# Joining the phases of a mixture-of-experts kernel: earlier input tiles, scatter sources on another queue, one stream for the last two phases, single-row adds

**Profile.** One profiled execution on the slowest core, in us unless ns is written; L12 is line 12 of the kernel. 1 busy time (PEld: TensorE's weight loads), 2 busy tenths in 40 slices (PEclk: granted clock), 3 DMA queues, 4 the chain that ended last, 5 costly groups with the idle time before them and its releaser, 6 DMA issues.

```text
span 1079.3 us, 19027 instructions
## 1 busy us (share of the span) xinstructions
PE 968.2 (90%) x5088; PEld 818.5 (76%) x5089; DVE 510.1 (47%) x1011; ACT 290.7 (27%) x590; POOL 423.8 (39%) x318
## 2 busy tenths in 40 slices
PE   5799999699649996799999999999999999968886
PEld 4575555366448995799999999999999999867785
DVE  5444444677646542333333333334333333237777
ACT  3341111133311221223232332333333233211121
POOL 0000000455004888354515563355555150066551
PEclk9899999899869999899999999999999999989999
DMA  5559970144444865434445445445544222187772
GB/s 178 188 188 397 392 269 1 60 162 159 172 123 155 272 241 202 156 94 165 160 167 171 163 160 175 165 160 172 168 160 168 86 81 78 49 209 221 212 206 97
DMA packets 116989, 183.55 MB, mean 170 GB/s; under 512 B 13408, under 2 KB 70752, under 8 KB 114016
## 3 DMA queue, kind: packets, MB, share of 16 engines
q1 hardware_dynamic: 102128, 99.57, 28.2%
q0 software_dynamic: 14832, 83.63, 22.5%
HBM read 111.85 MB, written 71.30 MB: 170 GB/s over the span
## 4 chain that ended last, share of the span: by engine, by line
PE 72%; DVE 11%; issue 6%; POOL 5%; DMA 3%; ACT 1%; SPq 1%; DVEq 0%; POOLq 0%; ACTq 0%
PE ps L728 10%; PE ps L730 10%; PE ps L729 10%; PE ps L745 6%; PE ps L747 5%; PE ps L746 5%; PE ps L682 5%; PE ps L595 5%; DVE res L1054 4%; POOL xslot_d L427 4%; PE ps L652 3%; PE ps L661 3%; PE ps L614 1%; PE ps L646 1%; PE ps L616 1%
## 5 line engine op out<-in xcount | busy, mean ns | idle before, releaser
L728 PE MATMUL ps<-whi,xhi 128*128 (+1 forms) x896 | 301.8, 337 | 39.7 <-DVE xlo L940 22.0
L730 PE MATMUL ps<-whi,xlo 128*128 (+1 forms) x896 | 291.3, 325 | 0.0
L729 PE MATMUL ps<-wlo,xhi 128*128 (+1 forms) x896 | 291.3, 325 | 0.0
L728 PEld LDWEIGHTS ps<-whi,xhi 128*128 128x128 f32 x896 | 171.1, 191 | 40.9 <-issue 32.7
L729 PEld LDWEIGHTS ps<-wlo,xhi 128*128 128x128 f32 x896 | 171.9, 192 | 0.0
L730 PEld LDWEIGHTS ps<-whi,xlo 128*128 128x128 f32 x896 | 170.6, 190 | 0.0
L946 DVE TENSOR_TENSOR hlo<-ps,hhi 128x384 fp32r<-128x384 f32 x112 | 62.5, 558 | 189.4 <-ACT hhi L572 189.0
L924 DVE TENSOR_TENSOR hx<-ps,sg 128x352 f32<-128x352 f32 x112 | 58.4, 522 | 193.8 <-ACT sg L558 193.8
L558 ACT ACTIVATE sg<-ps 128x352 f32<-128x352 f32 x112 | 52.1, 465 | 319.0 <-PE ps L730 319.0
L745 PE MATMUL ps<-whi,hhi 128*128 (+1 forms) x336 | 134.4, 400 | 3.8 <-DVE hlo L946 3.8
L747 PE MATMUL ps<-whi,hlo 128*128 (+1 forms) x336 | 133.1, 396 | 0.0
(11 more groups left out here) (145 smaller groups left out, 1205.0 us busy)
## 6 DMA issues: line engine op xcount, KB each, us to landing
raw<-wexp_in POOLq DMA_DIRECT2D x18, 2176.0 KB, 9.9
xslot_d<-zero SPq DMA_DIRECT2D x10, 2048.0 KB, 21.3
xg<-xslot_d SPq DMA_DIRECT2D x320, 64.0 KB
yslot_d<-ysb SPq DMA_DIRECT2D x80, 256.0 KB, 2.1
xg<-xn_d SPq DMA_DIRECT2D x128, 64.0 KB
head_in<-heads_in POOLq DMA_DIRECT2D x4, 1152.0 KB, 9.3
xq<-x_in SPq DMA_DIRECT2D x16, 256.0 KB, 2.8
gate_d<-gate_out SPq DMA_DIRECT2D x16, 256.0 KB, 2.0
```

Source lines behind the costliest of these rows:

```text
L728: pe.matmul(ps[:, 2 + m, 0:INTER], xh, wh, start=(k == 0), stop=False)
L729: pe.matmul(ps[:, 2 + m, 0:INTER], xh, wl, start=False, stop=False)
L730: mm = pe.matmul(ps[:, 2 + m, 0:INTER], xl, wh, start=False, stop=(k == KT - 1))
```

**Old kernel.**

| | before |
|---|---|
| median of 3 runs | 1083.69 us |
| profiled execution | 1080.87 us, span 1079.3 us |
| TensorE busy | 968.2 us (90%) |
| VectorE busy | 510.1 us (47%) |
| ScalarE busy | 290.7 us (27%) |
| GpSimd busy | 423.8 us (39%) |
| mean rate of DMA | 170 GB/s |

**Reference program.**

```python
x = x + xattn(layernorm(x), ctx, ctx, Wh, wg_w, wo_w, gamma, beta)   # x: (4, 512, 512) -> 2048 tokens
x = x + moe(layernorm(x), Wg, W1, W3, W2, Ws1, Ws3, Ws2)

def moe(xt, ...):                    # 16 experts of 352, top 4 of 2 groups, 2 shared experts
    scores = softmax(xt @ Wg.T)
    topi = top_k(masked_by_best_groups(scores), 4)
    h = silu(xt @ W1.T) * (xt @ W3.T)          # per expert
    y = sum over the 4 chosen experts of score * (h @ W2.T)
    z = silu(xt @ Ws1.T) * (xt @ Ws3.T) @ Ws2.T    # shared, 704 wide: two pieces of 352
    return y + z
```

**Change tried.** The first four input tiles of phase 0 are loaded inside the projection stage. SyncE, not GpSimd, loads the scatter sources, and scatter and gather read their indices straight from `sloti`, in unrolled code. The routed phase and the last shared phase are written as one `stream` on SyncE, ScalarE, TensorE and VectorE, so that tile 0 of the last phase follows tile 79 of the routed one without a drain. VectorE's first router steps move behind its first input tile. In the last phase VectorE adds the gathered rows one by one, five per tile, from the fourth tile on, in four places of the tile's work; the matmul result is added to `x1` on its own, and the output is stored from `x1`, not from `osb`.

```diff
+LAG, PACE = 3, 5
+def stream(eng, phases, aheads, ring, ramp=2):
+    most, least = max(aheads), min(aheads)
+    starts = [sum(ph[0] for ph in phases[:i]) for i in range(len(phases) + 1)]
+    def peeled(s):
+        for i, ahead in enumerate(aheads):
+            for p, (tiles, looped, fns, each_pass) in enumerate(phases):
+                t = s + ahead - starts[p]
+                if 0 <= t < tiles and fns[i]:
+                    fns[i](t, t % ring, t // ring)
...
 SyncE
-            pipeline(sp, NT, [(2, load_gate), (-1, store_xn), (1, load_x3)])
-            for p in range(2):
-                sp.wait_ge(xn_stored[p], 16 * (NT // 2))
-            sp.wait_ge(r_ready, NT)
+            def first_tiles(t, p, half):
+                if type(t) is int and t == NT - 2:
+                    sp.wait_ge(gated, XG)
+                    for r in range(XG):
+                        sp.wait_ge(xn_stored[r % 2], 16 * (r // 2 + 1))
+                        load_tile(0, xn_d)(r, r, 0)
+            pipeline(sp, NT, [(2, load_gate), (-1, store_xn), (1, load_x3), (0, first_tiles)])
...
+            def load_scat(t, r, turn):
+                if type(t) is not int or t >= XR:
+                    sp.wait_ge(scattered[r], 16 * TOPK * turn)
+                sp.dma_start(scat[:, r, :], rows(xn_d, t)).then_inc(scat_loaded[r], 16)
-            pipeline(sp, NT, [(XG, load_tile(0, xn_d))], ring=XG)
+            pipeline(sp, NT, [(XG, next_tile), (-2, load_scat)], ring=XG)
...
-            pipeline(sp, NR, [(XG, load_tile(NT, xslot_d)), (-1, store_y)], ring=XG)
-            pipeline(sp, NT, [(XG, load_tile(NT + NR, xn_d)), (-1, store_out)], ring=XG)
+            stream(sp, [(NR, True, (load_tile(NT, xslot_d), store_y, None), None),
+                        (NT, False, (load_tile(NT + NR, xn_d), None, store_out), None)], (XG, -1, -3), XG)
 GpSimd
-            pipeline(pool, NT, [(2, load_scat), (0, scatter)], ramp=XR, ring=XR)
+            for t in range(NT):
+                pool.wait_ge(scat_loaded[t % XR], 16 * (t // XR + 1))
+                for k in range(TOPK):
+                    pool.indirect_dma_start(
+                        out=xslot_d, out_offset=bass.IndirectOffsetOnAxis(ap=sloti[:, t * TOPK + k:t * TOPK + k + 1], axis=0),
+                        in_=scat[:, t % XR, :], in_offset=None).then_inc(scattered[t % XR], 16)
...
+            for t in range(NT):
+                if t >= GR:
+                    pool.wait_ge(comb, TOPK * (t - GR + 1))
+                for k in range(TOPK):
+                    pool.indirect_dma_start(
+                        out=gath[:, t % GR, k, :], out_offset=None, in_=yslot_d,
+                        in_offset=bass.IndirectOffsetOnAxis(ap=sloti[:, t * TOPK + k:t * TOPK + k + 1], axis=0)).then_inc(gathered[t % GR], 16)
 TensorE
-            phase(NT, NR, routed, load_words)
-            phase(NT + NR, NT, lambda t, place: (1, NW))
+            stream(pe, [(NR, True, (down(NT, routed), tr_h(NT), up(NT, routed)), load_words),
+                        (NT, True, (down(NT + NR, last), tr_h(NT + NR), up(NT + NR, last)), None)], (-1, 0, 1), XG)
 VectorE
-                if type(t) is int and t < 3:
-                    for part in ((r_experts,), (r_places, r_slots), (r_tables,))[t]:
+                if type(t) is int and t < 4:
+                    for part in ((r_scores, r_groups), (r_experts,), (r_places, r_slots), (r_tables,))[t]:
...
+            def add_last(t, r, turn):
+                p = r % 2
+                dve.wait_ge(mm2, NT + NR + t + 1)
+                if issued["comb"]:
+                    dve.wait_ge(comb, issued["comb"])
+                dve.tensor_tensor(x1[:, t:t + 1, :], x1[:, t:t + 1, :], ps[:, 5 + p:6 + p, :], ALU.add).then_inc(y_out, 1)
+            def combine(quarter):
+                def fn(s, r, turn):
+                    begin, end = (max(0, min(TOPK * NT, ((4 * u + v) - 4 * LAG) * PACE // 4)) for u, v in ((s, quarter), (s, quarter + 1)))
+                    for n in range(begin, end):
+                        t, k = n // TOPK, n % TOPK
+                        if k == 0:
+                            dve.wait_ge(gathered[t % GR], 16 * TOPK * (t // GR + 1))
+                        dve.wait_ge(y_out, issued["y_out"])
+                        if n:
+                            dve.wait_ge(comb, n)
+                        dve.scalar_tensor_tensor(x1[:, t:t + 1, :], gath[:, t % GR, k:k + 1, :], top8[:, t:t + 1, k],
+                                                 x1[:, t:t + 1, :], ALU.mult, ALU.add).then_inc(comb, 1)
+                return fn
-            r_scores()
-            r_groups()
-            pipeline(dve, NT, [..., (0, route)], ring=XG)
-            pipeline(dve, NR, [(2, x_turn(NT)), (1, x_low(NT)), (0, h_mult(NT)), (0, h_low(NT))], ring=XG)
-            pipeline(dve, NT, [(2, x_turn(NT + NR)), (1, x_low(NT + NR)), (0, h_mult(NT + NR)), (0, h_low(NT + NR)), (-1, combine), (-1, finish)], ring=GR)
+            pipeline(dve, NT, [..., (1, route)], ring=XG)
+            stream(dve, [(NR, True, (x_turn(NT), None, x_low(NT), None, h_mult(NT), None, None, h_low(NT), None), None),
+                         (NT, False, (x_turn(NT + NR), combine(0), x_low(NT + NR), combine(1), h_mult(NT + NR), add_last, combine(2),
+                                      h_low(NT + NR), combine(3)), None)], (2, 0, 1, 0, 0, -1, 0, 0, 0), XG)
```

More of the change, by code:

```diff
@@ L86, in pipeline @@
         peeled(s)
+def stream(eng, phases, aheads, ring, ramp=2):
[7 more added lines that the diff above has]
+                    fns[i](t, t % ring, t // ring)
+    at = -max(0, most)
+    for p, (tiles, looped, fns, each_pass) in enumerate(phases):
+        lo = starts[p] + min(max(0, ramp - least), tiles)
+        hi = max(lo, starts[p] + tiles - max(0, most))
+        hi = hi - (hi - lo) % ring if looped else lo
+        while at < lo:
+            peeled(at)
+            at += 1
+        if hi > lo:
+            with eng.Fori(0, (hi - lo) // ring) as j:
+                if each_pass:
+                    each_pass(j)
+                for u in range(ring):
+                    for i, ahead in enumerate(aheads):
+                        t = lo - starts[p] + u + ahead
+                        if fns[i]:
+                            fns[i](ring * j + t, t % ring, j + t // ring)
+            at = hi
+    while at < starts[-1] - min(0, least):
+        peeled(at)
+        at += 1
 def xattn_moe(nc, x, heads, wg, wo, gn, wr, wexp, tables, qdecay, out):
@@ L172, in xattn_moe @@
         gath = raw[:, :, :].rearrange("p a n -> p (a n)")[:, 0:GR * TOPK * D].rearrange("p (r k n) -> p r k n", r=GR, k=TOPK)
-        osb = sb3("osb", [P, 2, D], F32)
         rmax = sb3("rmax", [P, 2, NT], F32)
@@ L191, in xattn_moe @@
         sloti = sb3("sloti", [P, NT * TOPK], I32)
-        slotc = sb3("slotc", [P, XR, TOPK], I32)
         ecmp = sb3("ecmp", [1, NR, E], F32)
@@ L244, in xattn_moe @@
         scattered = [sem(f"scattered{r}") for r in range(XR)]
-        slotc_ready = sem("slotc_ready")
         gathered = [sem(f"gathered{r}") for r in range(GR)]
@@ L326, in load_tile, with next_tile @@
                 return fn
+            def first_tiles(t, p, half):
[5 more added lines that the diff above has]
+            pipeline(sp, NT, [(2, load_gate), (-1, store_xn), (1, load_x3), (0, first_tiles)])
+            for p in range(2):
+                sp.wait_ge(xn_stored[p], 16 * (NT // 2))
+            sp.wait_ge(r_ready, NT)
+            def next_tile(t, r, turn):
+                if type(t) is not int or t >= XG:
+                    load_tile(0, xn_d)(t, r, turn)
             def store_y(t, r, turn):
@@ L333, in store_out @@
             def store_out(t, r, turn):
-                p = r % 2
                 sp.wait_ge(y_out, 2 + NT + NR + t + 1)
-                sp.dma_start(rows(out, t), osb[:, p, :]).then_inc(out_stored[p], 16)
-            pipeline(sp, NT, [(XG, load_tile(0, xn_d))], ring=XG)
+                sp.wait_ge(comb, TOPK * (t + 1))
+                sp.dma_start(rows(out, t), x1[:, t, :]).then_inc(out_stored[r % 2], 16)
+            def load_scat(t, r, turn):
[3 more added lines that the diff above has]
+            pipeline(sp, NT, [(XG, next_tile), (-2, load_scat)], ring=XG)
             for r in range(XR):
                 sp.wait_ge(scattered[r], 16 * TOPK * (NT // XR))
-            pipeline(sp, NR, [(XG, load_tile(NT, xslot_d)), (-1, store_y)], ring=XG)
-            pipeline(sp, NT, [(XG, load_tile(NT + NR, xn_d)), (-1, store_out)], ring=XG)
+            stream(sp, [(NR, True, (load_tile(NT, xslot_d), store_y, None), None),
+                        (NT, False, (load_tile(NT + NR, xn_d), None, store_out), None)], (XG, -1, -3), XG)
             for p in range(2):
@@ L415, in _ @@
             pool.wait_ge(zeroed, 16 * (NR // 8))
[L417 to L425, removed]
+            for t in range(NT):
+                pool.wait_ge(scat_loaded[t % XR], 16 * (t // XR + 1))
                 for k in range(TOPK):
```

(46 more changed lines are left out.)

**After the run.** New time over old: 0.9521, so faster.

The changed kernel takes 1032.33 us (median of 8 runs, 1030.94 to 1035.4) against 1084.13 us (8 runs, 1082.97 to 1085.87): a ratio of 0.9521, 95% interval 0.9509 to 0.9533, or 51.8 us less. The profiled execution took 1032.19 us, with a span of 1030.4.

What follows compares the result with a forecast made beforehand. TensorE was taken to bound the kernel in its long feed-forward part, with the change acting where it stands still. The terms 12 + 12 + 11 + 10 = 45 us led from 1083.7 to 1038 us, range 1026 to 1052.

Steps and rivals of the forecast that it cites:

- first start: Start of shared phase 0: TensorE's wait falls from 17.4 us to about 5, 12 us saved.
- routed start: Start of the routed tiles: scattering ends earlier, TensorE's wait falls from 14.2 us to 2 or so, 12 us saved.
- The seam between the routed tiles and the last phase: Start of the last phase: one stream loses a 7.8 us start, a drained pipeline and some lower-clock matmuls, 11 us saved.
- Inside the last phase: Last phase: first three tiles at 6.2 us, then VectorE limits at about 7, tail loses adds, 10 us saved.
- The way to slower: Scatters saturate the DMA and hold back inputs, five adds stretch a last tile to 9 us: 1088 us; slower 0.02.

**Why the prediction was right, and where its terms were off.**

The kernel went from 1084.13 to 1032.33 us (ratio 0.9521, 0.9509 to 0.9533) because TensorE, which had 968.2 us of work in a span of 1079.3, lost 44 us of its idle time, and 4.6 us of its work, where it had run at the lower clock or been held up. The forecast was 1038 us within 1026 to 1052, made of four terms. Put back alone, the first start cost 15.7 us, the scatter sources 9.3, the drain between the last two phases 15.8, and one block for the adds 10.7. That these come to 51.5 us, next to the 51.8 measured, is partly luck: the last is not the whole change of that phase, the first includes 2 us of slower tiles at the routed start, and these medians move by some us between kernels in parts that no edit touched. In the profiled executions the four terms, forecast at 12, 12, 11 and 10 us, came to 13.6, 7.7, 11.8 and 16.2. The second was forecast 4 us too high and the fourth 6 too low, so that the sum came near is luck in part.

**The first start, forecast 12 us, was right.** The forecast read a wait of 17.4 us with the DMA engines 99% busy as input tiles queued with expert weights, and expected the tiles to be there when VectorE had done two small router steps. Before the change VectorE had all its first router steps behind it and then stood idle for an input tile:

```profile
303.86 0.73 DVE L933 STREAM_TRANSPOSE ps<-xg 128x512 f32<-128x512 f32 x1 [6.76 <-DMA xg<-xn_d]
```

TensorE's wait is now 3.8 us, 13.6 less, behind two router steps of 0.8 us in all. With late loads and the old order of VectorE put back it was 17.4 us again and the kernel took 1048.0; with the order alone put back it was 10.3 us and the kernel took 1042.1. The forecast gave the two parts one price: early loads bring 7.1 us of the 13.6, and moving 6 us of router steps behind the first input tile the other 6.5.

**The routed start, forecast 12 us, was too high.** The forecast had the last scatter 25 us earlier (12 for an earlier start, 13 for a shorter scattering) and TensorE's work in front of it 12 us earlier, so that the wait went from 14.2 to about 2 us. It is 6.6 us. TensorE's last matmul of phase 0 ends 14.4 us earlier (422.6 to 408.2) and the scattering starts 14.7 us earlier (333.5 to 318.8), so these two cancel. The term that was off is the length: 96.1 us before, forecast 83, measured 88.7 (318.8 to 407.55). The 1.3 us for each scatter are right (1.27 from start to start), but three waits for sources, now loaded by SyncE, add 5.7 us: the idle times of 0.72, 1.64 and 3.30 us in these rows of GpSimd's timeline of the changed kernel.

```profile
350.81 0.97 POOL L469 DMA_INDIRECT xslot_d<-scat,sloti  x1 [0.72 <-DMA scat<-xn_d]
357.25 0.97 POOL L469 DMA_INDIRECT xslot_d<-scat,sloti  x1 [1.64 <-DMA scat<-xn_d]
370.43 0.97 POOL L469 DMA_INDIRECT xslot_d<-scat,sloti  x1 [3.30 <-DMA scat<-xn_d]
```

SyncE's queue shows why. It issues each source behind an input tile of phase 0, and these go out every 6.2 us or so, at TensorE's pace, while four scatters take 5.1 us:

```profile
352.42 0.35 SPq L385 DMA_DIRECT2D scat<-xn_d  x1
356.49 1.88 SPq L350 DMA_DIRECT2D xg<-xn_d  x4
358.67 0.35 SPq L385 DMA_DIRECT2D scat<-xn_d  x1
```

The forecast had seen that sources and input tiles now stand in one order and feared for the input tiles; it was the scatters that waited. No kernel with another order on SyncE was run. With the source loads and the index copies back on GpSimd the wait was 13.6 us and the kernel took 1041.6.

The 2 us were also out of reach. From the last landing of a scatter to the first routed matmul 7.3 us pass before the change (429.55 to 436.82) and 7.2 after (407.55 to 414.74): a SyncE issue, a load, a transpose and a split. Being the same, this refill does not explain the miss, but it must start before TensorE is done to be hidden. With four of 64 scatters left out the input was there in time, and 2.9 us of wait were left for VectorE's work in between. How much above that the wait lies varies: with this part as changed it was 6.6, 5.5 and 4.5 us in three kernels.

**The seam between the routed tiles and the last phase, forecast 11 us, was right.** From the last routed tile's up matmuls to the next tile's it took 18.1 us before and 6.3 after, 11.8 less. With the drain put back alone it was 19.9 us and the kernel took 1048.2.

**Inside the last phase, forecast 10 us, was too low: 16.2.** The forecast had three tiles at 6.2 us and the other twelve at about 7, with VectorE as the limit, so 103 us for the 15 steps from the phase's first tile to its last. They took 96.5 us (108.7 before): the tiles with adds take 6.51 us, close to the 6.26 of a tile without them, and VectorE (busy 62.2 of 65.1 us) and TensorE (64.0) are both nearly full. The forecast gives no working for its 7 us; VectorE's 78% of 7.2 us and one more add of 0.76 come to 6.4. What it left out is that the place of an add changes what it costs. In one block the same five adds took 0.82 us each and left VectorE idle 0.57 us in front of the low part of h; a tile took 7.47 us and the kernel 1043.0. In four places they take 0.70 each and the idle time is filled. The places alone are 10.1 of the 12.2 us by which the 15 steps became shorter (108.7 before, 106.6 in one block, 96.5 in four places). The tail behind the last tile's start gave 3.9 more (17.7 to 13.8), as the forecast had said; that part and the remaining 2.1 us no run takes apart.

The Trainium skill (VectorE: DVE Perf Modes, The DRAIN you can't avoid) says that a pipeline flush follows every VectorE instruction, that eight chained copies took as long with a semaphore after each as with one after the last, and also that an instruction which isn't held starts earlier. The rows here are in keeping with the last of these, though no run took a semaphore out: 0.82 us for an add that is followed by one waiting for it, 0.62 to 0.67 where an instruction on another tile follows. For such neighbours the measured price decides, not the rule that a semaphore costs nothing.

**The way to slower did not happen.** Inputs were not held back in phase 0: it took 115.3 us (116.2 before), TensorE was busy in all of 345 to 370 us with the DMA engines at 0.81, and no last tile took 9 us (the longest took 6.8).

**What to carry to other kernels.**

Where a busy engine stands still between phases, follow its first instruction back step by step and sum the refill (landing, issue, load, transpose, split): here 7.2 us remained behind the last scatter, and a faster producer hides them only if it ends that much before the engine's last work. When loads move to a queue that also carries others, ask for both kinds at whose pace they now go out; here the scatter sources went at TensorE's pace, and the scattering lost 5.7 us by it. Work that a nearly full vector engine does on the side is best cut into single instructions and put between those that wait for other engines or that would otherwise wait for each other; with the same adds the kernel was 10.7 us faster this way. An early load is worth its full wait only if the engine that consumes it has nothing else in front.

**What the runs showed of the hardware that was not expected.**

The price of a wait does not follow its length. The table has TensorE's wait at the routed start in all eight profiled executions, its granted clock during that wait (1.00 is 2.4 GHz, 0.50 is 1.2 GHz), and by how much the first two routed tiles exceeded 6.26 us each, the time of a tile at the full clock. Each row is one execution.

| kernel | wait, us | clock in the wait | extra time of two tiles, us |
|---|---|---|---|
| four scatters left out | 2.9 | 1.00 | 0.0 |
| adds in one block | 4.5 | 1.00 | 1.6 |
| VectorE's order put back | 5.4 | 0.94 | 4.4 |
| last two phases drained | 5.5 | 0.73 | 1.8 |
| first start put back | 6.1 | 0.92 | 4.2 |
| the changed kernel | 6.6 | 0.83 | 2.1 |
| scatter sources on GpSimd | 13.6 | 0.69 | 2.3 |
| before the change | 14.2 | 0.66 | 1.8 |

Only the shortest wait was free. In the two dearest restarts the clock fell late in the wait, so that most of its time at the lower level came in the first tile, rose again at the end of that tile, and fell a second time in the next: tiles of 9.0 and 7.9 us in the kernel with VectorE's order put back. Its windows, the wait and the two tiles, then a piece of each tile:

```profile
417.10:422.50 5.40, 0.00 (x0) 0.00 (x1) 2.71 (x4) 1.20 (x2) 5.40 (x1) 0.94 0.49 135
422.50:431.40 8.90, 7.47 (x27) 6.95 (x27) 1.83 (x3) 0.74 (x2) 5.70 (x4) 0.65 0.50 137
431.40:439.30 7.90, 7.81 (x35) 7.31 (x36) 2.29 (x4) 1.17 (x3) 0.00 (x0) 0.78 0.54 229
...
430.00:431.40 1.40, 0.55 (x3) 0.31 (x3) 0.49 (x1) 0.28 (x1) 0.00 (x0) 1.00 0.77 224
...
433.00:435.00 2.00, 2.00 (x8) 2.00 (x8) 0.41 (x1) 0.00 (x0) 0.00 (x0) 0.50 0.97 418
```

In front of the second fall TensorE was busy 0.55 of 1.40 us. Why the clock falls at another point in one execution than in the next, these runs do not show. The Trainium skill (TensorE: Matmul & The Clock Gate, Part 1: The HAM clock gate) says that "the default state is throttled, and activity releases the throttle"; the rows agree that a restart after an idle spell can begin at the lower level.
